# Convolution: ScalarE instead of VectorE divides the sums of a frame's products by the number of channels

## The edit

`mean` moves from VectorE's program to ScalarE's. There it stands behind `bend(v, 0, 3)`, the second of the step's own bends, and ahead of `square(v, 1, 3)`. The multiplication by -1/512 is now a Copy activation with a scale. Its waits are the same two semaphores, and it raises the same one, for which `fill` waits on VectorE as before. The means of the two first frames, ahead of the loop, stay on VectorE.

```diff
--- before.py
+++ after.py
@@ -1402,6 +1402,12 @@
                 act.wait_ge(std_turned, 2 * v + g + 1)
                 act.activation(high[:, g, :], bank[:, 1 - g, SPARE, 0:P], ACT.Copy).then_inc(std_high, 1)
 
+            def mean(w):
+
+                act.wait_ge(tap_done, 2 * w + 2)
+                act.wait_ge(full_done, 2 * w)
+                act.activation(tap_mean[:], tap_sum[:], ACT.Copy, scale=-1.0 / C).then_inc(mean_done, 1)
+
             def bend(v, g, j):
                 b, f = v // TO, v % TO
                 act.wait_ge(lifted, NT * v + LIFT_AT[g, j])
@@ -1439,6 +1445,8 @@
                 square(v, 1, 1)
                 bend(v, 0, 0)
                 bend(v, 0, 3)
+                if v + 2 < STEPS:
+                    mean(v + 2)
                 square(v, 1, 3)
                 root(v, 1)
                 bend(v, 0, 1)
@@ -1569,7 +1577,6 @@
                 variance(v, 1, 2, 3)
                 add(v, 0, 3)
                 if v + 2 < STEPS:
-                    mean(v + 2)
                     fill(v + 2, v % 2, 0)
                 levels(v, 1)
             inverse(STEPS - 1, 1)
```

## What the kernel has to compute

```python
top_feat = local_feat[..., top_A]               # rows chosen by an argmax
y = conv_general_dilated(x, conv_w, window_strides=(1,), padding='VALID', feature_group_count=c)
y = y + conv_b[None, :, None]
mu = jnp.mean(y, axis=-1, keepdims=True)        # over the 512 channels
var = jnp.mean(jnp.square(y - mu), axis=-1, keepdims=True)
ln = (y - mu) * lax.rsqrt(var + LN_EPS) * ln_gamma + ln_beta
act = jnp.where(ln >= 0, ln, NEG_SLOPE * ln)
out = jnp.mean(act, axis=1)                     # over the 26 output frames
```

## The kernel as it stood

| | |
|---|---|
| Time, median of 3 runs | 5500.44 us (5495.53 to 5500.95) |
| The profiled execution's own time, its span | 5499.97 us, 5498.2 us |
| Busy: TensorE, VectorE, ScalarE, GpSimd | 89%, 82%, 66%, 45% of the span |
| The division (line 1490), 208 instructions | min 135, median 163, max 1103 ns |
| A step without `finish`, from one `levels` of group 1 to the next | 4007.94 to 4018.34: 10.40 us |
| A step with `finish`, the same | 4112.90 to 4124.76: 11.86 us |

### Its profile

The page is one execution under the profiler, slowest core; times in us unless marked ns, Lnnn a source line. Parts: engine busy times, 40 slices in busy tenths (PEclk is TensorE's granted clock), DMA queues, the critical chain, the costliest instruction groups (busy, mean ns, idle before and its releaser), DMA issues. The chain is left out here.

```text
span 5498.2 us, 75548 instructions
## 1 busy us (share of the span) xinstructions
PE 4866.1 (89%) x23936; PEld 3653.1 (66%) x23936; DVE 4503.7 (82%) x7803; ACT 3602.5 (66%) x7666; POOL 2448.2 (45%) x1540
## 2 busy tenths in 40 slices
PE   7999899999999996776777779989898989898987
PEld 6888788888888885555555545555555655565655
DVE  4333588888888885677776789999999999999998
ACT  3333577777777774223232248888888888888887
POOL 1000000000000002344333448898989898989897
PEclk9999999999999998888888889999999999999999
DMA  5665433333333332232322234444444444444443
GB/s 191 208 212 194 134 93 93 92 89 86 88 93 93 92 89 84 88 115 97 112 94 92 79 118 133 146 140 147 137 149 140 146 140 146 137 152 137 149 137 122
DMA packets 471612, 684.72 MB, mean 125 GB/s; under 512 B 99889, under 2 KB 230961, under 8 KB 471218
## 3 DMA queue, kind: packets, MB, share of 16 engines
q1 hardware_dynamic: 471218, 679.89, 39.8%
HBM read 478.43 MB, written 201.33 MB: 124 GB/s over the span
## 5 line engine op out<-in xcount | busy, mean ns | idle before, releaser
L1615 PE MATMUL p_bank<-p_g_h,p_win 128*128 128x512 f32 (+1 forms) x3328 | 1419.8, 427 | 96.3 <-DVE p_total L1525 84.0
L1615 PE MATMUL p_bank<-p_g_l,p_win 128*128 128x512 f32 (+1 forms) x3328 | 1318.6, 396 | 0.0
L1354 POOL TENSOR_TENSOR p_total<-p_total,p_bent 128x512 f32<-128x512 f32 x800 | 1147.2, 1444 | 213.0 <-ACT p_bent L1419 213.0
L1615 PEld LDWEIGHTS p_bank<-p_g_h,p_win 128*128 128x128 f32 (+1 forms) x3328 | 631.8, 190 | 462.3 <-issue 278.3
L605 DVE TENSOR_REDUCE p_nmax<-p_score 128x1 f32<-128x1024 f32 x512 | 627.2, 1225 | 165.7 <-PE p_score L484 165.6
L1344 POOL TENSOR_TENSOR p_g_l<-p_full,p_g_h 128x512 fp32r<-128x512 f32 (+1 forms) x416 | 710.1, 1707 | 89.6 <-ACT p_g_h L1386 77.1
L572 ACT ACTIVATE p_e_h<-p_turned 128x512 fp32r<-128x512 f32 x1024 | 556.6, 597 | 291.0 <-PE p_turned L496 290.8
L1615 PEld LDWEIGHTS p_bank<-p_g_l,p_win 128*128 128x128 f32 (+1 forms) x3328 | 634.6, 191 | 100.4
L855 POOL MEMSET p_ident<- 128x128 f32 x1 | 0.2, 205 | 1525.4 <-POOLq L362 1525.4
L612 DVE TENSOR_TENSOR p_e_l<-p_turned,p_e_h 128x512 fp32r<-128x512 f32 x1024 | 655.9, 682 | 10.7 <-ACT p_e_h L572 2.1
L562 ACT ACTIVATE p_expd<-p_score,p_nmax 128x1024 f32<-128x1024 f32 x512 | 574.1, 1121 | 11.0 <-DVE p_nmax L605 11.0
(11 more groups left out here) (196 smaller groups left out, 8480.5 us busy)
## 6 DMA issues: line engine op xcount, KB each, us to landing
p_win<-chosen SPq DMA_DIRECT2D x416, 256.0 KB, 2.8
p_win<-chosen SPq DMA_DIRECT2D x416, 192.0 KB, 3.1
p_f_win<-feat_rows SPq DMA_DIRECT2D x208, 256.0 KB, 3.7
p_f_win<-feat_rows SPq DMA_DIRECT2D x208, 192.0 KB, 4.1
p_x_tok<-in_x SPq DMA_DIRECT2D x16, 2048.0 KB, 10.9
qk_hi<-p_qk_out SPq DMA_DIRECT2D x64, 512.0 KB, 2.7
qk_lo<-p_qk_out SPq DMA_DIRECT2D x64, 512.0 KB, 3.6
v_split<-p_v_out SPq DMA_DIRECT2D x64, 512.0 KB, 3.2
```

Source lines behind the costliest of these rows:

```text
L1354: pool.tensor_tensor(row, row, bent[:, g, j - 1, :], ALU.add).then_inc(pool_added, 1)
L1615: ins = pe.matmul(bank[:, g, j, :], win[rows, v % 2, c, t * P:(t + 1) * P], gg[rows, v % 2, c, :], start=c == 0 and part == 0, stop=c == 1 ...
```

## A guess before measuring

Ordinary steps were taken as bound by waits from TensorE's transpose through ScalarE's copy to VectorE's levels, finish steps by gapless GpSimd. 14 us gained against about 8 us lost gave 5494 us, range 5477 to 5510 us.

## Timing with the edit

Change in run time: -0.15%.

The changed kernel takes 5490.41 us (median of 20 runs, 5483.16 to 5504.27) against 5499.58 us before (20 runs): a ratio of 0.9985 with a 95% interval of 0.9978 to 0.9992, so 0.15% faster. The two profiled executions have spans of 5489.5 and 5498.2 us.

The account below looks back on a forecast made before the run.

Parts of the forecast that it names:

- Ordinary steps: Roughly 150 convolution steps without finish: ScalarE's added instruction of about 0.2 us costs 0.02 to 0.08 us each, 3 to 12 us in all.
- The chain that the prediction feared: In steps without finish, ScalarE's root slides and with it the operand of TensorE's transpose; part of 0.02 to 0.08 us more.
- Removing VectorE's 0.16 us: In steps without finish, taking the division off VectorE frees nothing, as its levels wait for ScalarE's copy.
- The subtraction slips in ahead of GpSimd's second operation: In the 56 steps with finish, VectorE's subtraction, without the division before it, ends about a microsecond earlier.
- Most of this is not kept: In steps with finish GpSimd is busy without a gap, so most of the subtraction's microsecond is lost again.
- the gain: 14 us gained in steps with finish: 5.6 us from GpSimd's interruptions and 8.4 us from other engines running ahead.
- the second term: Once a batch, other engines run about 1.2 us further ahead before waiting for GpSimd's low part: 7 x 1.2 = 8.4 us.
- the first term: In steps with finish, the division no longer interrupts GpSimd, 0.1 us a step: 56 x 0.1 = 5.6 us.
- the loss: About 8 us lost, set against the 14 us gained; steps without finish were put at 3 to 12 us more in all.

## Afterwards

### Why the prediction was right

**The cause.** Nearly all of the time, 8.4 us, came from the steps in which GpSimd also finishes a tile of the batch before, and the few behind them; 1.7 us came from the first batch, which has no such steps, and about 1 us was lost elsewhere. In the steps with the tile the multiplication by -1/512 on VectorE sat out a GpSimd operation and then used the gap between GpSimd's two operations, so that the subtraction behind it sat out the second one too: 0.69 and 1.76 us for about 0.16 and 0.75 us of work. This was shown with the division left on VectorE at its place, and only turned into a reciprocal, which runs in the middle of a GpSimd operation in 0.16 us: the kernel took 5491.86 us, against 5490.41 us for the change and 5499.58 us before, and the steps at issue gave 8.5 us in its trace. It was shown from the other side too: with GpSimd's two operations left out, the kernels without and with the change took 5416.89 and 5418.49 us, and the same steps took 114.45 us for eleven in both.

The Trainium skill, page "SBUF — State Buffer", section "Who interferes with whom", says that VectorE and GpSimd share a pair of ports which one of them holds for a whole instruction, that a `tensor_scalar`, which the multiplication by a constant is, can run in a mode that takes that pair, that an operation with two inputs in SBUF contends with GpSimd's reads, and that one with at most one such input outside these modes doesn't contend. The rows of this case agree: in the kernel before, the multiplication lasted 0.67 to 0.73 us in 63 of its 206 uses in the loop, each of them beside a GpSimd operation, and the reciprocal, of the same 128x2 values, never above 0.159 us.

**Point by point.**

- Ordinary steps: forecast 0.02 to 0.08 us longer each, 3 to 12 us in all. This step of the sum missed: they take 10.40 us before and after. ScalarE's new instruction was taken at 0.2 us, as long as it lasts; but the one behind it starts 0.09 us after it, and the slack of 0.19 us that the prediction had read covers that. The forecast also had the square root on ScalarE slide and with it the input of TensorE's transpose. The root does slide, by 0.1 us, but in these steps the transpose comes when TensorE's own multiplications ahead of it are done, and ScalarE's copy waits for the transpose. From the pair of ScalarE operations ahead of the division to that copy it is 2.84 us in both traces. With the division left out of the loop altogether, the kernel took 5494.24 us, no faster than with it on ScalarE. The chain that the prediction feared is there in one kind of step, the first of a batch: TensorE idles until the root has come, 0.20 us before and 0.28 after, and the step takes 10.31 us instead of 10.20, 0.8 us in all.
- Removing VectorE's 0.16 us frees nothing in ordinary steps: right for all batches but the first, since VectorE now waits 0.38 us for ScalarE's copy. The first batch was missed: there some steps took 10.5 to 10.6 us before and 10.4 after, and its 25 steps gave 1.7 us. The same 25 steps took 261.28 us with a reciprocal on VectorE and 259.64 us with no division, so it is VectorE's instruction that counts there.
- The subtraction slips in ahead of GpSimd's second operation: right, it ended 0.55 us after the first one's end, and it lasted at most 1.31 us in 50 of the 56 steps, where it had taken 1.76 us or more in all of them.
- Most of this is not kept, since GpSimd has no gap: right. The first two steps behind a first finish fell from 11.80 and 11.87 to 10.44 and 10.60 us, 2.6 us, and of these 1.2 us a batch were left when GpSimd had caught up. From there on TensorE waits for the low part of the operands, which GpSimd forms, and the steps take 11.6 to 12.3 us.
- The split of the gain: forecast 5.6 us for one interruption of GpSimd less in each of 56 steps, and 8.4 us for the other engines running ahead. Measured are 8.4 us for both together over the seven batches, and it is chance that this is the figure of the second term alone. GpSimd's busy time in the stretches fell by 2.5 us, under half of the first term: VectorE no longer disturbs GpSimd with the division, but its subtraction holds up an operation that it left alone before (1.63 us instead of 1.29). GpSimd's idle time fell by 5.9 us, 0.8 us a batch, where 1.2 had been forecast for the running ahead.
- In sum 14 us gained less about 8 us lost were forecast, 6 us, and 9.2 us were measured. In the traces the convolution became 9.1 us shorter: 8.4 us in the stretches and 1.7 us in the first batch, less about 1 us elsewhere. The mechanism in the steps with the tile was right. That the time came so close was also luck: the gain was put some 4 us too high (14 us against 10.1 us) and the loss some 7 us too high (about 8 us against 1), so that two misses partly cancelled.

### What to carry to other kernels

A short instruction can cost far more than its length where it has to sit out another engine's operation, and more still when it uses up the gap that a longer one behind it needs. Look at the slowest instances of a group, not at its median: here a median of 0.163 us hid 63 instances of 0.67 to 0.73 us, all of them beside a GpSimd operation. A kind of operation that isn't held up, at the same place, can then bring as much as moving the work to another engine (the reciprocal tried here gives other numbers, so it shows the cause and is no replacement). And where the other engine has no gap left, an engine that runs ahead only keeps what that engine's idle time gives.

### What the hardware showed beside that

TensorE's granted clock fell to 1.2 GHz, half its level of 2.4 GHz, 21 times in the steps of the changed kernel, for 3.4 or 6.8 us each, and never in the steps of the kernel before. The stretches around the first fall (us, busy us of PE, PEld, DVE, ACT and POOL, then the granted clock, DMA share and GB/s):

```profile
3557.00:3566.00 9.00, 8.49 (x39) 5.42 (x37) 8.92 (x19) 7.82 (x19) 8.92 (x7) 1.00 0.42 142
3566.00:3569.00 3.00, 1.36 (x7) 1.03 (x7) 2.29 (x5) 1.82 (x6) 3.00 (x3) 1.00 0.53 171
3569.00:3571.00 2.00, 2.00 (x9) 0.93 (x7) 1.60 (x4) 1.84 (x4) 1.92 (x3) 0.56 0.62 207
3571.00:3573.00 2.00, 2.00 (x8) 1.49 (x5) 1.93 (x3) 1.97 (x6) 2.00 (x2) 0.50 0.00 0
```

TensorE had been busy 8.49 of 9 us, then idled 1.64 us for GpSimd's low part, and the clock fell about 1.5 us after it went on. All 21 falls come within 1.6 us of the end of such an idle stretch of 1.6 us; three more such stretches had no fall. The kernel before, with idle stretches of under 1 us in its steps, had none. The Trainium skill, page "TensorE: Matmul & The Clock Gate", section "What's actually happening", describes these two levels and that the engine's recent activity picks between them; the trace agrees.

What a fall costs depends on where it comes. In the three kernels that gained (the change, the reciprocal, no division), the eleven steps of a batch took 124.5 to 125.0 us where the clock was back at its upper level within 95 us of their start, while GpSimd set the pace. Where it came back only at about 98 us or at 106 to 107 us, as GpSimd catches up, they took 125.2 to 125.5 us, and in the two batches where it stayed low until 110 us, 126.99 and 126.76 us. Three batches of the changed kernel are of the middle kind. GpSimd was idle 4.5 to 4.7 us in them and 3.9 us in the other four, so an estimate from these is that the falls take back 0.6 to 0.8 us in each of the three, about 2 us in all. Whether the falls alone make this difference wasn't tested: no run keeps GpSimd's low part late and the clock up.
